# A graph layer and an attention layer in one kernel: work units of two graphs side by side in each iteration, exponentials in place, own buffers for the normalised x

**Trace summary.** How to read it: one execution, slowest core, us unless ns; L and a number is a source line. 1 busy time by engine, 2 the same in 40 slices (tenths; PEclk the granted TensorE clock), 3 DMA queues, 4 the chain that set the end, 5 groups by cost and what they waited for, 6 DMA issues and landing times.

```text
span 1249.3 us, 30351 instructions
## 1 busy us (share of the span) xinstructions
PE 1183.5 (95%) x10706; PEld 1010.1 (81%) x10706; DVE 917.1 (73%) x2607; ACT 780.9 (63%) x1764; POOL 339.6 (27%) x906
## 2 busy tenths in 40 slices
PE   6789999999999999999999999999999999999876
PEld 5668888888888888888888888888888888888754
DVE  3547778687877868777777777868787786877766
ACT  3146667666666666657666666766766666665765
POOL 3203132141322314232231413224132231412121
PEclk9899999999999999999999999999999999999989
DMA  5092936729095591928539093662919458190850
GB/s 181 14 154 70 158 88 100 151 44 190 27 146 109 72 179 30 160 71 132 119 63 188 18 166 80 112 139 47 187 30 148 105 75 176 32 147 32 121 83 18
DMA packets 91589, 130.02 MB, mean 104 GB/s; under 512 B 7336, under 2 KB 42288, under 8 KB 91440
## 3 DMA queue, kind: packets, MB, share of 16 engines
q1 hardware_dynamic: 91440, 128.09, 57.4%
HBM read 44.18 MB, written 8.39 MB: 42 GB/s over the span
## 4 chain that ended last, share of the span: by engine, by line
PE 78%; DVE 11%; issue 3%; DMA 3%; POOL 2%; ACT 1%; SPq 1%; DVEq 0%; POOLq 0%; ACTq 0%
PE job L381 39%; PE turn L504 13%; PE ctx_ps L529 9%; PE score L488 7%; PE ctx_ps L554 5%; DVE masked L708 3%; PE job L427 2%; DVE stats L866 2%; PE ctx_ps L540 2%; DVE y L858 1%; DMA out<-out_sb 1%; DVE hids_l L831 1%; DMA q_stack<-q_l 1%; PE job L460 1%; ACT hid L621 1%
## 5 line engine op out<-in xcount | busy, mean ns | idle before, releaser
L606 ACT ACTIVATE probs<-masked,shift 128x512 f32<-128x512 f32 x512 | 366.3, 717 | 124.9 <-POOL shift L943 124.9
L708 DVE CUSTOM_DVE_ANT_0 masked<-score,mask 128x512 f32<-128x512 f32 x512 | 330.5, 683 | 112.3 <-PE score L488 111.0
L943 POOL TENSOR_SCALAR shift<-rowmax 128x1 f32<-128x1 f32 x512 | 108.8, 213 | 725.4 <-DVE rowmax L708 724.1
L504 PE MATMUL turn<-ident,probs 128*128 128x128 f32 x2048 | 271.3, 274 | 12.2 <-DVE probsT L721 7.7
L504 PEld LDWEIGHTS turn<-ident,probs 128*128 128x128 f32 x2048 | 234.0, 141 | 41.9 <-ACT probs L606 13.3
L592 ACT ACTIVATE probsT<-turn 128x512 f32<-128x512 f32 x384 | 226.7, 590 | 43.8 <-PE turn L504 43.8
L488 PE MATMUL score<-k_stack,q_stack 128*128 128x512 f32 x512 | 188.6, 443 | 23.2 <-DVE rowmax L708 16.5
L631 ACT ACTIVATE prod_h<-job 128x512 fp32r<-128x512 f32 x96 | 57.5, 598 | 144.8 <-PE job L381 144.8
L529 PE MATMUL ctx_ps<-probsT,v_use 128*32 128x128 f32 x4096 | 139.2, 277 | 1.0 <-DVE probsT L721 1.0
L529 PEld LDWEIGHTS ctx_ps<-probsT,v_use 128*32 128x32 f32 x4096 | 104.6, 110 | 22.8 <-issue 21.5
L488 PEld LDWEIGHTS score<-k_stack,q_stack 128*128 128x128 f32 x512 | 83.1, 199 | 38.9 <-DVE rowmax L708 29.2
(11 more groups left out here) (102 smaller groups left out, 2381.6 us busy)
## 6 DMA issues: line engine op xcount, KB each, us to landing
adj_in<-in_adj SPq DMA_DIRECT2D x16, 1024.0 KB, 8.1
mask<-in_adj SPq DMA_DIRECT2D x64, 256.0 KB, 11.7
k_stack<-k_h SPq DMA_DIRECT2D x64, 256.0 KB, 5.7
k_stack<-k_l SPq DMA_DIRECT2D x64, 256.0 KB, 8.5
q_stack<-q_h SPq DMA_DIRECT2D x64, 256.0 KB, 11.9
q_stack<-q_l SPq DMA_DIRECT2D x64, 256.0 KB, 12.7
x_in<-in_x SPq DMA_DIRECT2D x16, 512.0 KB, 9.7
v_use<-v_new SPq DMA_DIRECT2D x32, 256.0 KB, 9.4
```

The costliest lines, as they stand in the source:

```text
L504: last = pe.transpose(turn_ps[k % 2][:, c * P:(c + 1) * P], probs[:, k % 4, c * P:(c + 1) * P], ident[:])
L606: act.activation(probs[:, k % 4, :], masked[:, k % MASKED, :], ACT.Exp, bias=shift[:, h:h + 1], scale=SCORE_SCALE, accum_out=rowsum[:, ste ...
L708: dve.tensor_tensor_reduce(masked[:, i % MASKED, :], score_ps[i % 2][:], mask[:, t, :], 1.0, float(np.finfo(np.float32).min), ALU.mult, AL ...
L943: pool.tensor_scalar(shift[:, h:h + 1], rowmax[:, h:h + 1], -SCORE_SCALE, None, ALU.mult).then_inc(shift_ready, 1)
```

**Old kernel.**

| | before |
|---|---|
| median of 3 runs | 1250.05 us (1249.41 to 1250.31) |
| profiled execution | 1251.08 us, its span 1249.3 us |
| TensorE matmul busy | 1183.5 us (95%) |
| TensorE weight load busy | 1010.1 us (81%) |
| VectorE busy | 917.1 us (73%) |
| ScalarE busy | 780.9 us (63%) |
| GpSimd busy | 339.6 us (27%) |
| mean granted TensorE clock | 0.991 |

**Reference program.**

```python
# x (16, 512, 256), adj (16, 512, 512) symmetric pattern, weights (256, 256), 8 heads of 32
def gcn(x, adj, W, b): return adj @ (x @ W) + b
h = relu(gcn(x, adj, W1, b1))
h = relu(gcn(h, adj, W2, b2))
x = layernorm(x + gcn(h, adj, W3, b3))
q, k, v = (x @ W.T + b, split in 8 heads)
scores = q @ k.T * 32 ** -0.5 * (2 * adj)
ctx = softmax(scores) @ v
out = layernorm(x + ctx @ Wo.T + bo)
```

**Modification.**

- The plan of an iteration now holds units of up to three graphs: of the graph whose attention runs (its last two projections, Q1 and K1), of the next (the second half of its second layer up to V) and of the one after that (transposes of adj up to the first half of the second layer). No pair is without a unit. Products over several chunks may be cut at any chunk; which PSUM bank a job takes is worked out from the plan, oldest free first.
- The transposes of the normalised x go to buffers of their own (`xts`), no longer to those of the hidden layer (`hids`). The hidden layer `hid` now shares its memory with `y1`.
- Masked scores are written to a ring of six places, and the exponential is taken in place there; before there were four places for masked scores and four for probabilities.
- The output product stands between the pair's two transposes instead of behind the context product.
- The first layer norm's last step is done for one half in pair 6 and for the other in pair 7. Loads and copies are issued in another order, adj is loaded ahead of x at the start, and the one-time work on weights and biases stands in other pairs.

```diff
@@ -33,53 +33,46 @@
 ADJ_T, AX, H1, S2, H2, S3, OUT3, X_T, K0, Q0, V, K1, Q1 = 0, 4, 6, 8, 10, 12, 14, 18, 20, 21, 22, 24, 25
 JOBS = 26
 JOB_BANKS = 3
-BANK = [(j + (j >= X_T)) % JOB_BANKS for j in range(JOBS)]
-PARTS = [2 if j in (AX, AX + 1, H1, H1 + 1, H2, H2 + 1) else 1 for j in range(JOBS)]
+CHUNKS = {**{j: 1 for j in range(JOBS)}, AX: 4, AX + 1: 4, H1: 2, H1 + 1: 2, H2: 4, H2 + 1: 4}
 PLAN = {
-    0: [(0, 0), (1, 0), (2, 0)],
-    1: [(3, 0), (AX, 0)],
-    2: [(AX, 1), (AX + 1, 0)],
-    3: [(AX + 1, 1), (H1, 0), (H1 + 1, 0)],
-    4: [(H1, 1), (H1 + 1, 1)],
-    5: [(S2, 0), (S2 + 1, 0)],
-    6: [(H2, 0), (H2 + 1, 0)],
-    7: [(H2, 1), (H2 + 1, 1)],
-    8: [(S3, 0), (S3 + 1, 0)],
-    9: [(OUT3, 0), (OUT3 + 1, 0)],
-    10: [(OUT3 + 2, 0), (OUT3 + 3, 0)],
-    12: [(X_T, 0), (X_T + 1, 0)],
-    13: [(K0, 0), (Q0, 0)],
-    14: [(V, 0), (V + 1, 0)],
-    15: [(K1, 0), (Q1, 0)],
+    0: [(1, H2, 2, 4)],
+    1: [(1, H2 + 1, 2, 4), (0, Q1, 0, 1)],
+    2: [(1, S3, 0, 1)],
+    3: [(1, S3 + 1, 0, 1), (0, K1, 0, 1)],
+    4: [(1, OUT3, 0, 1)],
+    5: [(1, OUT3 + 1, 0, 1), (1, OUT3 + 2, 0, 1)],
+    6: [(1, OUT3 + 3, 0, 1), (2, ADJ_T, 0, 1)],
+    7: [(2, AX, 0, 1), (2, ADJ_T + 1, 0, 1), (2, ADJ_T + 2, 0, 1), (2, ADJ_T + 3, 0, 1)],
+    8: [(1, X_T, 0, 1), (1, X_T + 1, 0, 1), (2, AX, 1, 3)],
+    9: [(1, K0, 0, 1), (1, Q0, 0, 1)],
+    10: [(2, AX, 3, 4), (2, AX + 1, 0, 2)],
+    11: [(2, AX + 1, 2, 4), (2, H1, 0, 1), (2, H1 + 1, 0, 1)],
+    12: [(1, V, 0, 1), (2, H1, 1, 2), (2, H1 + 1, 1, 2)],
+    13: [(1, V + 1, 0, 1), (2, S2, 0, 1)],
+    14: [(2, S2 + 1, 0, 1)],
+    15: [(2, H2, 0, 2), (2, H2 + 1, 0, 2)],
 }
-for last in (False, True):
-    made = [j for pair in sorted(PLAN) for j, part in PLAN[pair] if part == (PARTS[j] - 1 if last else 0)]
-    assert made == list(range(JOBS))
+FIRST_PAIR = min(p for p in PLAN for off, *_ in PLAN[p] if off == 2)
...
-AHEAD = 3
-QKVO = ((1, 2, 4), (0, 4, 6), (2, 10, 11), (3, 10, 12))
-GCN_PAIR, BIAS_PAIR = 0, 1
+SPLIT_X_SLOTS, LO_OF_X_SLOTS = (2, 4), (4, 5, 6, 7)
+NORM1_PAIRS = (6, 7)
+RESIDUAL_SLOTS, X_WITH_BIAS_SLOTS = (8, 9, 10, 11), (16, 18, 20, 22)
+QKVO = ((1, (-1, 0), (-1, 1)), (0, (-1, 1), (-1, 3)), (2, (-1, 2), (-1, 4)), (3, (-1, 4), (-1, 5)))
+GCN_AT, ORDER_BIASES_AT, BIASES_AT = (-2, 7), (-2, 7), (-2, 8)
 DRAIN_SLOTS = NORM2_LAG - 3
...
-    MASKED = 4
+    SOFT = 6
...
         prod = [sb(f"prod_{k}", [P, NT * F], F32R) for k in "hl"]
-        hid = sb("hid", [P, FC, N])
         hids = [sb(f"hids_{k}", [P, FC, N], F32R) for k in "hl"]
...
+        xts = [sb(f"xts_{k}", [P, FC, N], F32R) for k in "hl"]
         y1 = sb("y1", [P, 2, 2, F])
+        hid = y1[:].rearrange("p a k f -> p a (k f)")
...
-        masked = sb("masked", [P, MASKED, N])
-        probs = sb("probs", [P, 4, N])
+        probs = sb("probs", [P, SOFT, N])
...
+        def soft(b, slot):
+            return (b * SLOTS + slot) % SOFT
...
         def pairs(b):
             if b == -2:
-                return range(PAIRS - AHEAD, PAIRS)
+                return range(FIRST_PAIR, PAIRS)
             return range(DRAIN_SLOTS // 2 if b == B else PAIRS)
...
+        ended, scalar_ended, bank_of, had_bank = {}, {}, {}, {}
+        free_banks, holder = list(range(JOB_BANKS)), [None] * JOB_BANKS
+        for b in range(-2, B):
+            for p in pairs(b):
+                for (_, off), j, lo, hi in units_in(b, p):
+                    key = b + off, j
+                    if lo == 0:
+                        bank_of[key] = free_banks.pop(0)
+                        had_bank[key] = holder[bank_of[key]]
+                        holder[bank_of[key]] = key
+                    if hi == CHUNKS[j]:
+                        ended[key] = len(ended) + 1
+                        scalar_ended[key] = len(scalar_ended) + (j not in VECTOR_ONLY)
+                        if j in VECTOR_ONLY:
+                            del scalar_ended[key]
+                        free_banks.append(bank_of[key])
+        def finished(graph, j):
...
+            sp.dma_start(adj_in[:], adj_v[0]).then_inc(adj_loaded, 16)
             sp.dma_start(x_in[:], x_v[0]).then_inc(x_loaded, 16)
-            sp.dma_start(adj_in[:], adj_v[0]).then_inc(adj_loaded, 16)
...
-                load_mask_of_previous = b >= 0
-                if load_mask_of_previous:
-                    stack_group(b - 1, 1, "k")
-                    stack_group(b - 1, 1, "q")
-                    store((b, -1), 0)
+                if b > 0:
                     load_mask(b - 1, NT - 1)
-                    store((b, -1), 1)
+                store((b, -1), 0)
+                stack_group(b - 1, 1, "q")
+                copy_v(b - 1, 1)
+                store((b, -1), 1)
+                stack_group(b - 1, 1, "k")
+                store((b, -1), 2)
+                store((b, -1), 3)
+                if b == B:
+                    return
                 load_adj(b)
-                if load_mask_of_previous:
-                    copy_v(b - 1, 1)
-                    store((b, -1), 2)
-                    store((b, -1), 3)
-                if b == B:
-                    return
-                load_mask(b, 0)
+                if b >= 0:
+                    load_mask(b, 0)
                 stack_group(b, 0, "k")
                 stack_group(b, 0, "q")
-                load_mask(b, 1)
-                load_mask(b, 2)
                 load_x(b)
+                if b >= 0:
+                    load_mask(b, 1)
                 copy_v(b, 0)
+                if b >= 0:
+                    load_mask(b, 2)
+            load_adj(-2)
             load_x(-2)
+            for t in range(NT):
+                load_mask(-1, t)
             for b in range(-1, B + 1):
                 iteration(b)
...
+            def job(graph, j, lo, hi):
+                bank = bank_for(graph, j)
+                if lo == 0 and (previous := had_bank[graph[0] + graph[1], j]) is not None:
+                    pe.wait_ge(job_done, ended[previous])
                 if j == ADJ_T:
...
                         n = 2 * (j - V) + t
                         last = three(bank[:, t * F:(t + 1) * F],
-                                     lambda i, c: hids[i][:, c, n * P:(n + 1) * P],
+                                     lambda i, c: xts[i][:, c, n * P:(n + 1) * P],
                                      lambda i, c: w_qkv[i][:, 2, c, :], FC)
                 else:
                     g = 0 if j < V else 1
                     w = 0 if j in (Q0, Q1) else 1
                     last = three(bank[:], lambda i, c: w_qkv[i][:, w, c, g * P:(g + 1) * P],
-                                 lambda i, c: hids[i][:, c, :], FC, sources=sources)
-                if part == PARTS[j] - 1:
+                                 lambda i, c: xts[i][:, c, :], FC, sources=sources)
+                if hi == CHUNKS[j]:
                     last.then_inc(job_made, 1)
...
             def iteration(b):
                 for p in pairs(b):
-                    graph, r = ahead(b, p)
                     first, second = 2 * p, 2 * p + 1
-                    if starting(graph):
-                        for n, (w, turn_pair, _) in enumerate(QKVO):
-                            if r == turn_pair:
-                                turn_weights(n, w)
                     turn(b, first)
+                    out_product(b, second)
                     turn(b, second)
                     context(b, second)
-                    out_product(b, second)
                     turn_reciprocals(b, second)
                     scores(b, first)
                     scores(b, second)
-                    for j, part in PLAN.get(r, []):
-                        job(graph, j, part)
-                    if starting(graph) and r == BIAS_PAIR:
+                    for unit in units_in(b, p):
+                        job(*unit)
+                    for n, (w, turn_at, _) in enumerate(QKVO):
+                        if (b, p) == turn_at:
+                            turn_weights(n, w)
+                    if (b, p) == BIASES_AT:
                         turn_biases()
...
                     act.wait_ge(rinv_raw, n)
-                act.activation(probs[:, k % 4, :], masked[:, k % MASKED, :], ACT.Exp, bias=shift[:, h:h + 1],
+                ring = probs[:, soft(graph[0] + graph[1], k), :]
+                act.activation(ring, ring, ACT.Exp, bias=shift[:, k % 8:k % 8 + 1],
                                scale=SCORE_SCALE, accum_out=rowsum[:, step % 2, h:h + 1]).then_inc(probs_ready, 1)
             def job(graph, j):
...
                 t = i // GROUP % NT
                 made = due(graph, SLOTS, i + 1)
-                used = due(graph, SLOTS, i + 1 - MASKED)
+                used = due(graph, SLOTS, i + 1 - SOFT)
                 loaded = due(graph, 16, 16)
                 dve.wait_ge(scores_made, made)
                 if used is not None:
-                    dve.wait_ge(probs_ready, used)
+                    dve.wait_ge(turned, used)
```

(136 more changed lines are left out.)

16 lines of the change are left out of this document (4 added, 12 removed).

**Forecast.** The prediction took TensorE to bound the kernel, with only idle time to fill. Its terms summed as 1250 - 17 (thin pairs) - 3 (start and end) + 8 (new wait in pair 7) = 1238 us, range 1224 to 1253 us.

**After the run.** Run time stayed within half a per cent, up by 0.48%.

The kernel after takes 1255.40 us (median of 6 runs, 1253.52 to 1257.31), the kernel before 1249.73 us (median of 6 runs, 1248.84 to 1251.82) on the same chip. The ratio is 1.0048, 95% interval 1.0038 to 1.0059: 5.7 us slower, where 12 us faster had been forecast, and outside the stated range. The profiled execution has a span of 1253.5 us.

A forecast was written before the change was run, and what follows sets the result against it.

The forecast's parts named there:

- TensorE bounds the kernel, and the change can only fill its idle time: From 102 to 1170 us TensorE is busy for 1047.4 of 1068.0 us; no product goes, only 20.6 us idle there can be filled.
- Filling the thin pairs gives 17 us: Steady part: scores in pairs with few or no jobs wait 0.91 us for VectorE's mask; work in every pair gives -17 us.
- the place of the output product: Output product between the pair's transposes: claimed only to loosen waits that are short already, with no term in the sum.
- The ring of six: Ring of masked scores and exponentials: claimed only to loosen waits that are short already, with no term in the sum.
- A new wait in pair 7 costs 0.5 us per graph, 8 us in all: Pair 7: three adj transposes share two banks, as AX holds the third; emptying waits for VectorE's masks and subtraction; +8 us.
- Start and end together give 3 us: Second graph's units fill gaps at the start, but more work precedes first scores; last graphs' iterations get thinner; together -3 us.
- The strongest way to the other side: Pairs 7 and 12: VectorE's emptying bursts delay masks, scores and exponentials; 24 us plus longer start, 1258 us; slower given 0.14.

**Why the prediction was wrong.**

The main cause: in pair 7 of each iteration the new plan puts a chunk of AX, the product of adj with x, ahead of the last three transposes of adj, and TensorE stands still there for 3.1 us per graph (43.1 us in 14 graphs between 102 and 1100 us). That eats what the fuller pairs give. With this one chunk moved to pair 8 and all else of the change kept, the kernel takes 1223.07 us, a ratio of 0.978 to the kernel before, where the change as it was made has 1.0048.

- "TensorE bounds the kernel, and the change can only fill its idle time": right in the first half. TensorE was busy for 1047.4 of 1068.0 us in the middle before, and the waits of the scores for the masks (12.8 us) and of products for the hidden layer (3.5 us) are gone after the change. But the time recorded as busy is not fixed either: it fell from 1183.5 to 1168.9 us after the change, and to 1176.1 us with the chunk of AX in pair 8.
- "Filling the thin pairs gives 17 us": right in size, in part by luck. With the stall mostly removed the time from graph to graph fell from 74.1 to 72.8 us, and the 13 whole periods together by 16.3 us. But the listed waits, the thing to be filled, fell only from 16.3 to 8.1 us in 14 graphs, as a new wait of 0.56 us per graph came up. The rest came out of time recorded as busy: behind its wait of 0.91 us the pair of scores in a thin pair was busy for 1.12 us, where it takes 0.71 us elsewhere, and the place of the output product, put at nothing, gives about 0.2 us per graph. The ring of six adds none, as four places, with the chunk in pair 8, gave 1222.02 us. Which share the buffers for the normalised x and the order of the loads have wasn't tried.
- "A new wait in pair 7 costs 0.5 us per graph, 8 us in all": this is the step that failed. The place was right and the size off by six: 1.05 and 2.04 us per graph. Moving the one chunk gave back 32 us, four times the term of 8. Two things were left out. First, the chunk of AX itself needs the low part of the first transpose of adj, and VectorE makes that at the very end of pair 6, behind a wait of 0.67 us for GpSimd's residual, two normalisations, a sum and its moments. TensorE does nothing until then. Second, for the bank of the second transpose I set the masks and the subtraction against TensorE's work, and only mentioned the normalisation. In truth VectorE entered pair 7 late, at 638.02 us in the graph looked at, when the scores had been made at about 637.2 us, and had about 3.3 us of copies, masks, reciprocals and normalisations ahead of that subtraction.
- That VectorE's order sets the end of this stall, and not the sum of two waits, was shown twice. With the chunk put behind two of the three transposes the waits were 0.16 and 2.91 us, the same 3.1 us in all. With two normalisations of 0.65 us moved behind the subtractions the second wait fell from 2.04 to 1.39 us and the time to 1246.02 us.
- By the Trainium skill, page "PSUM — Partial Sum Buffer", section "Engine vs sequencer instructions", the queues of ScalarE, VectorE and GpSimd are strictly first in, first out, and matmuls start and complete in program order. The trace agrees: the 0.65 us of normalisations taken from ahead of the subtraction came off TensorE's wait in full.
- "Start and end together give 3 us": too small. Up to the second graph's transposes of x the kernel took 0.8 us more, from the fifteenth graph's on 10.1 us less, 9.3 us less together; with the chunk in pair 8 it was 4.4 and 7.6 us less. Within the start, the way to the first transposes of x became 9.2 us longer, as TensorE does 3.5 us more work for the second graph before them and idles 5.7 us more; 4.7 us of waiting there are the same stall of pair 7 (2.95, 0.98 and 0.81 us). That work is then missing from the next stretch, which became 8.3 us shorter. The end became shorter, since the last graphs bring less work to it; that this is the only reason wasn't tried.
- So in the prediction's own terms, the filling and the two ends came out at about 16 and 12 us without the stall, and the stall took 32 us: 1250 - 16 - 12 + 32 = 1254 us. Some 3 of these 32 us are a lower clock of TensorE behind the wait of 2.04 us in two of the 14 iterations of the profiled execution, which the sum did not have.
- The strongest way to the other side named a burst of VectorE in pairs 7 and 12, with late masks and exponentials, and 1258 us. The time came close to it by chance, and not by late exponentials: it was a job of TensorE that waited for VectorE's last job. In pair 12 nothing shows among TensorE's waits.

**What to carry to other kernels.**

When a plan is levelled by the work of the bounding engine, level it by the dependent engine's order too: for each unit that reads what another engine makes in the pair before, list all that this engine does ahead of it, with its own waits, and place the unit only behind that. A unit that comes too early costs twice, once by its own wait and once by the bank that it holds from the units behind it. Of two waits in a row, removing the first gives nothing where both end with the same queue; a mean load that fits says little about a pair in which the emptying of several banks falls together.

Averages over all graphs can mislead as well. Over 15 distances of the marks the kernel after looked only 0.2 us per graph slower (1108.8 against 1106.3 us in all), because its first and last distance are 8.3 and 2.6 us shorter; an undisturbed period is 0.7 us longer.

**What the runs showed of the hardware.**

The same length of gap is not always followed by a lower clock. In the kernel with the chunk of AX behind two of the three transposes of adj, TensorE had a gap of 2.7 to 2.9 us in each of 14 iterations. In nine of them the granted clock was then 0.50 for some microseconds, and the four transposes behind the gap took 1.11 or 1.12 us; in five it stayed at 1.00, and they took 0.66 us. One of each:

```profile
645.63 1.12 PE L447 MATMUL job<-ident,adj_in 128*128 128x128 f32 x4 [2.91 <-DVE adjT_l L864]
```

```profile
799.50 0.66 PE L447 MATMUL job<-ident,adj_in 128*128 128x128 f32 x4 [2.91 <-DVE adjT_l L864]
```

With gaps of 1.05 and 2.04 us, in the kernel after, it happened in two of 14 iterations, at 416 and at 942 us. Windows around the first of them:

```profile
414.00:416.00 2.00, 0.02 (x1) 0.03 (x1) 1.97 (x8) 0.62 (x2) 0.23 (x2) 1.00 0.00 0
416.00:418.00 2.00, 2.00 (x10) 2.00 (x11) 0.80 (x2) 0.92 (x2) 0.00 (x0) 0.52 0.00 0
```

A fall of the clock made its period 1.5 to 2.7 us longer. Both kernels stood still for 3.1 us per graph, and where no fall came their periods are the same, 74.9 and 74.8 us. So the same idle time, spread in another way, came with nine falls instead of two, and the whole kernel with them took 13.5 us more, 1% of the time. What decides in a single iteration whether the clock falls, these runs don't show.
